# Weights of the linear attention and of two plain networks loaded, and some split, in the phase in front of their use

**Trace summary.** The page is one execution under the profiler, slowest core; times in us unless marked ns, Lnnn a source line. Parts: engine busy times, 40 slices in busy tenths (PEclk is TensorE's granted clock), DMA queues, the critical chain, the costliest instruction groups (busy, mean ns, idle before and its releaser), DMA issues. The chain is left out here.

```text
span 3884.5 us, 189323 instructions
## 1 busy us (share of the span) xinstructions
PE 3664.8 (94%) x70910; PEld 2936.8 (76%) x70910; DVE 3139.0 (81%) x9411; ACT 2885.5 (74%) x8517; POOL 2454.0 (63%) x2552
## 2 busy tenths in 40 slices
PE   6769999999999999999999999999999999899997
PEld 3458888678887788876888868888688886466665
DVE  5778888788887788877888878888788887666667
ACT  4658888578886688875888848888488885677775
POOL 2647777477774677755777647777377772455553
PEclk8879999999999999999999999999999999899997
DMA  1013333233333233332333323333233331100000
GB/s 42 6 38 84 81 81 82 62 81 81 81 80 79 64 82 81 81 88 52 82 82 81 82 60 81 80 82 82 60 85 81 81 82 43 35 1 0 0 0 28
DMA packets 305289, 245.99 MB, mean 63 GB/s; under 512 B 74485, under 2 KB 299860, under 8 KB 304340
## 3 DMA queue, kind: packets, MB, share of 16 engines
q1 hardware_dynamic: 305108, 243.72, 24.8%
HBM read 24.54 MB, written 2.12 MB: 7 GB/s over the span
## 5 line engine op out<-in xcount | busy, mean ns | idle before, releaser
L1220 POOL TENSOR_TENSOR wa_t<-wa_t,wa_rn 128x512 f32<-128x512 f32 x768 | 786.4, 1045 | 280.3 <-DVE wa_rn L1048 277.4
L880 ACT ACTIVATE wa_pb<-wa_sc,wa_nm 128x64 f32<-128x64 f32 x3072 | 672.6, 330 | 365.4 <-DVE wa_nm L1070 337.9
L1226 POOL TENSOR_TENSOR wa_t<-wa_t 128x512 f32<-128x512 f32 x384 | 496.9, 1294 | 402.5 <-DVE wa_t L1024 402.2
L1022 DVE TENSOR_TENSOR wa_t<-wa_pj,wa_ctab 128x512 f32<-128x512 f32 x768 | 528.1, 688 | 206.0 <-PE wa_ta L624 136.2
L45 PE MATMUL wa_pj<-lw_wqkv_high,wa_xhigh 128*128 128x512 f32 x1152 | 531.9, 462 | 36.1 <-DVE wa_t L1024 17.9
L863 ACT ACTIVATE wa_sq<-wa_pj 128x512 f32<-128x512 f32 x768 | 486.4, 635 | 60.2 <-PE wa_pj L47 57.9
L1235 POOL TENSOR_TENSOR wa_t<-wa_t 128x512 f32<-128x512 f32 x384 | 490.9, 1278 | 0.0
L47 PE MATMUL wa_pj<-lw_wqkv_high,wa_xlow 128*128 128x512 f32 x1152 | 459.5, 399 | 0.0
L46 PE MATMUL wa_pj<-lw_wqkv_low,wa_xhigh 128*128 128x512 f32 x1152 | 456.9, 397 | 1.3 <-issue 1.3
L1030 DVE TENSOR_REDUCE wa_raw<-wa_sq 128x16 f32<-128x1024 f32 x384 | 449.4, 1170 | 0.0
L683 PE MATMUL wa_ob<-wa_oT,lw_wo 128*128 128x128 f32 x3120 | 418.1, 277 | 2.9 <-DVE wa_on L1082 2.7
(11 more groups left out here) (287 smaller groups left out, 8626.8 us busy)
## 6 DMA issues: line engine op xcount, KB each, us to landing
wa_vv<-wa_vt SPq DMA_DIRECT2D x2304, 65.0 KB
wa_vv<-wa_vt SPq DMA_DIRECT2D x1152, 32.5 KB
lw_wqkv<-L_ffn_Wqkv SPq DMA_DIRECT2D x6, 1536.0 KB, 6.2
lw_xs<-yT SPq DMA_DIRECT2D x96, 64.0 KB
lw_fs<-yT SPq DMA_DIRECT2D x48, 128.0 KB
lw_xs<-yT SPq DMA_DIRECT2D x96, 63.8 KB
lw_fs<-yT SPq DMA_DIRECT2D x96, 63.8 KB
lw_wo<-L_ffn_Wo SPq DMA_DIRECT2D x6, 512.0 KB, 4.2
```

The costliest lines, as they stand in the source:

```text
L880: last = nc.scalar.activation(pb[:, u.par(2), p, e, :], SC[:, e, p * KEYS:(p + 1) * KEYS], ACT.Exp, bias=nm[:, u.par(2), e, p:p + 1])
L1022: nc.vector.tensor_tensor(t1[:, b, j], x, table(ctab, slice(0, HD)), ALU.mult)
L1220: nc.gpsimd.tensor_tensor(here, here, rn[:, u.par(1), j * HG:(j + 1) * HG].unsqueeze(2).broadcast_to((128, HG, HD)), ALU.mult).then_inc(s. ...
L1226: nc.gpsimd.tensor_tensor(t1[:, b, 0], t1[:, b, 0], t2[:, b, 0], ALU.add).then_inc(s.qadd_done, 1)
```

**Old kernel.**

- time, median of three: 3890.16 us
- profiled execution, its own time: 3886.54 us
- its span: 3884.5 us
- TensorE matmuls busy: 3664.8 us (94%)
- VectorE busy: 3139.0 us (81%)
- ScalarE busy: 2885.5 us (74%)
- GpSimd busy: 2454.0 us (63%)
- mean granted TensorE clock: 0.975 of full speed

**Reference program.**

```python
h = _layernorm(x) * (1 + ca) + sa
x = x + ga * _L0_attn_ref(h, ...)   # linear attention, then a plain network on its output:
    # a = _ln(out, ga, ba); h = a + (gelu(a @ W1 + b1) @ W2 + b2); return h + x      W1 128x512, W2 512x128
h = _layernorm(x) * (1 + cb) + sb
x = x + gb * _L0_ffn_ref(h, ...)    # six layers of local attention (16 heads, windows of 32) and gated networks
h = _layernorm(x) * (1 + ca) + sa   # ca, sa, cb, sb, ga, gb of the second layer from here on
x = x + ga * _L1_attn_ref(h, ...)   # multi-query attention with a relative bias
h = _layernorm(x) * (1 + cb) + sb
x = x + gb * _L1_ffn_ref(h, ...)    # plain network: gelu(h @ w1 + b1) @ w2 + b2
```

**Modification.** Two classes hold the weights of a linear attention and of a network, with memory and semaphores that outlive a phase. The 22 loads of the linear attention are issued in n0 behind the loads of x of groups 2 to 7 (two, then four at a time). The seven loads of m0 are issued when the linear attention starts, and GpSimd splits w1 and w2 there in four operations, at the ends of turns 1 to 4. Those of m1 are issued when n3 starts and split by GpSimd in n3. In the networks the loads and weight splits are gone. Of the diff the allocations and the names of semaphores are left out.

```diff
-LA_POOL = [("rA", 0), ("rV", 0), ("y", 5), ("vt", 1), ("r2", 3)]
+LA_POOL = [("rA", 0), ("rV", 0), ("y", 5), ("vt", 1), ("r2", 3), ("split", 0)]
...
+class LinearWeights:
+
+
+    def __init__(self, nc, ctx, w):
+        sb = lambda n, s, d=F32: ctx.enter_context(nc.sbuf_tensor("la_" + n, s, d))
+        self.wqkv = sb("wqkv", [128, 3, D])
+        self.wf = sb("wf", [128, 2, D])
+        self.vec = sb("vec", [128, 11])
+        self.gvb = sb("gvb", [128, 2, D])
+        self.hmask = sb("hmask", [128, D])
+        self.hsel = sb("hsel", [128, HEADS])
+        self.hprobe = sb("hprobe", [128, HEADS])
+        self.hselT = sb("hselT", [HEADS, 128])
+        self.loaded = nc.alloc_semaphore("la_loaded")
+        self.pairs = [(self.wqkv[:, n, :], v) for n, v in enumerate((w.Wq, w.Wk, w.Wv))]
+        self.pairs += [(self.wf[:, n, :], v) for n, v in enumerate((w.Wfq, w.Wfk))]
+        self.pairs += [(self.vec[:, n:n + 1], v.unsqueeze(1)) for n, v in enumerate(
+            (w.bq, w.bk, w.bv, w.gq, w.betaq, w.gk, w.betak, w.bfq, w.bfk, w.ga, w.ba))]
+        self.pairs += [(self.gvb[:, n, :], v.unsqueeze(0).broadcast_to((128, D))) for n, v in enumerate((w.gv, w.betav))]
+        self.pairs += [(self.hmask[:, :], w.c_hmask), (self.hsel[:, :], w.c_hsel), (self.hprobe[:, :], w.c_hprobe),
+                       (self.hselT[:, :], w.c_hselT)]
+
+    def load(self, sp, n):
+
+        for dst, src in self.pairs[max(4 * n - 10, 0):max(4 * n - 6, 0)]:
+            sp.dma_start(dst, src).then_inc(self.loaded, 16)
+
+
+def linear_attention(nc, g, w, lw, later):
 
     yT, ident = g.yT, g.ident
     with ExitStack() as ctx:
         sb = lambda n, s, d=F32: ctx.enter_context(nc.sbuf_tensor("la_" + n, s, d))
         ps = lambda n: ctx.enter_context(nc.psum_tensor("la_" + n, [128, GRP], F32))
-        sem = phase_semaphores(nc, ctx, "la_")
+        sem = phase_semaphores(nc, ctx, "la_", [lw.loaded])
...
             @block.sync
             def _(sp):
-                for n, v in enumerate((w.Wq, w.Wk, w.Wv)):
-                    sp.dma_start(wqkv[:, n, :], v).then_inc(s.loaded, 16)
-                for n, v in enumerate((w.Wfq, w.Wfk)):
-                    sp.dma_start(wf[:, n, :], v).then_inc(s.loaded, 16)
-                for n, v in enumerate((w.bq, w.bk, w.bv, w.gq, w.betaq, w.gk, w.betak, w.bfq, w.bfk, w.ga, w.ba)):
-                    sp.dma_start(vec[:, n:n + 1], v.unsqueeze(1)).then_inc(s.loaded, 16)
-                for n, v in enumerate((w.gv, w.betav)):
-                    sp.dma_start(gvb[:, n, :], v.unsqueeze(0).broadcast_to((128, D))).then_inc(s.loaded, 16)
-                for dst, v in ((hmask, w.c_hmask), (hsel, w.c_hsel), (hprobe, w.c_hprobe), (hselT, w.c_hselT)):
-                    sp.dma_start(dst[:, :], v).then_inc(s.loaded, 16)
+                later.load(sp, 0)
 
             ALL_LOADED = 16 * 22
 
             @block.tensor
             def _(pe):
-                pe.wait_ge(s.loaded, ALL_LOADED)
+                pe.wait_ge(lw.loaded, ALL_LOADED)
...
-                spelled(LA_POOL, dict(rA=deviations_qk, rV=deviations_v, vt=values, r2=deviations2, y=residual))
+                spelled(LA_POOL, dict(rA=deviations_qk, rV=deviations_v, vt=values, r2=deviations2, y=residual,
+                                      split=lambda u: later.split(pool, u.at, None)))
...
+class NetworkWeights:
+
+
+    def __init__(self, nc, ctx, tag, zero, w1_d, b1_d, w2_d, b2_d):
+        sb = lambda n, s, d=F32: ctx.enter_context(nc.sbuf_tensor(tag + n, s, d))
+        parts = ("high", "low")
+        self.w1 = sb("w1", [128, MLP])
+        self.w2 = sb("w2", [128, MCH, D])
+        self.b1 = sb("b1", [128, MCH])
+        self.b2 = sb("b2", [128, 1])
+        self.w1p = [sb("w1_" + n, [128, MLP], F32R) for n in parts]
+        self.w2p = [sb("w2_" + n, [128, MCH, D], F32R) for n in parts]
+        self.w1_d, self.b1_d, self.w2_d, self.b2_d = w1_d, b1_d, w2_d, b2_d
+        self.loaded, self.w1_split, self.w2_split = (nc.alloc_semaphore(tag + n) for n in ("loaded", "w1_split", "w2_split"))
+        self.nc, self.zero = nc, zero
+
+    def load(self, sp, n):
+
+        if n > 0:
+            return
+        sp.dma_start(self.w1[:, :], self.w1_d).then_inc(self.loaded, 16)
+        for j in range(MCH):
+            sp.dma_start(self.b1[:, j:j + 1], self.b1_d[j * 128:(j + 1) * 128].unsqueeze(1)).then_inc(self.loaded, 16)
+        sp.dma_start(self.w2[:, :, :], self.w2_d.rearrange("(j p) n -> p j n", p=128)).then_inc(self.loaded, 16)
+        sp.dma_start(self.b2[:, :], self.b2_d.unsqueeze(1)).then_inc(self.loaded, 16)
+
+    def split(self, pool, n, out_done):
+
+        nc = self.nc
+        if n == 1:
+            pool.wait_ge(self.loaded, 16 * (3 + MCH))
+            nc.gpsimd.tensor_tensor(self.w1p[0][:, :], self.w1[:, :], self.zero.broadcast_to((128, MLP)), ALU.add).then_inc(self.w1_split, 1)
+        if n == 2:
+            pool.wait_ge(self.w1_split, 1)
+            nc.gpsimd.tensor_tensor(self.w1p[1][:, :], self.w1[:, :], self.w1p[0][:, :].bitcast(F32),
+                                    ALU.subtract).then_inc(self.w1_split, 1)
+        if n == 3:
+            nc.gpsimd.tensor_tensor(self.w2p[0][:, :, :], self.w2[:, :, :], self.zero.unsqueeze(2).broadcast_to((128, MCH, D)),
+                                    ALU.add).then_inc(self.w2_split, 1)
+        if n == 4:
+            pool.wait_ge(self.w2_split, 1)
+            nc.gpsimd.tensor_tensor(self.w2p[1][:, :, :], self.w2[:, :, :], self.w2p[0][:, :, :].bitcast(F32),
+                                    ALU.subtract).then_inc(self.w2_split, 1)
+
+
+def plain_mlp(nc, tag, g, src, nw, gate, skip=None, out_d=None):
...
-            @block.sync
-            def _(sp):
-                sp.dma_start(w1[:, :], w1_d).then_inc(loaded, 16)
-                for j in range(MCH):
-                    sp.dma_start(b1[:, j:j + 1], b1_d[j * 128:(j + 1) * 128].unsqueeze(1)).then_inc(loaded, 16)
-                sp.dma_start(w2[:, :, :], w2_d.rearrange("(j p) n -> p j n", p=128)).then_inc(loaded, 16)
-                sp.dma_start(b2[:, :], b2_d.unsqueeze(1)).then_inc(loaded, 16)
-                if out_d is not None:
+            if out_d is not None:
+                @block.sync
+                def _(sp):
...
-                nc.vector.tensor_copy(w1p[0][:, :], w1[:, :]).then_inc(w1_split, 1)
-                dve.wait_ge(w1_split, 1)
-                nc.vector.tensor_tensor(w1p[1][:, :], w1[:, :], w1p[0][:, :].bitcast(F32), ALU.subtract).then_inc(w1_split, 1)
...
-                    if u.at == 0 and u.loop is None:
-                        pool.wait_ge(loaded, 16 * (3 + MCH))
-                        nc.gpsimd.tensor_tensor(w2p[0][:, :, :], w2[:, :, :], g.zero.unsqueeze(2).broadcast_to((128, MCH, D)),
-                                                ALU.add).then_inc(w2_split, 1)
-                        pool.wait_ge(w2_split, 1)
-                        nc.gpsimd.tensor_tensor(w2p[1][:, :, :], w2[:, :, :], w2p[0][:, :, :].bitcast(F32),
-                                                ALU.subtract).then_inc(w2_split, 1)
...
-        layernorm_modulate(nc, "n0_", g, g.yT, mod(0, 1), mod(0, 0), from_dram=a["L0_attn_x"])
         w = pick("L0_attn_")
-        with nc.sbuf_tensor("aT", [128, TOK], F32) as g.aT:
-            linear_attention(nc, g, w)
-            plain_mlp(nc, "m0_", g, g.aT, w.W1, w.b1, w.W2, w.b2, mod(0, 2), skip=g.yT)
+        with ExitStack() as outer:
+            g.aT = outer.enter_context(nc.sbuf_tensor("aT", [128, TOK], F32))
+            network = NetworkWeights(nc, outer, "m0_", g.zero, w.W1, w.b1, w.W2, w.b2)
+            with ExitStack() as inner:
+                linear = LinearWeights(nc, inner, w)
+                layernorm_modulate(nc, "n0_", g, g.yT, mod(0, 1), mod(0, 0), from_dram=a["L0_attn_x"], load=linear.load)
+                linear_attention(nc, g, w, linear, network)
+            plain_mlp(nc, "m0_", g, g.aT, network, mod(0, 2), skip=g.yT)
...
-        layernorm_modulate(nc, "n3_", g, g.yT, mod(1, 4), mod(1, 3))
         w = pick("L1_ffn_")
-        plain_mlp(nc, "m1_", g, g.yT, w.w1, w.b1, w.w2, w.b2, mod(1, 5), out_d=out)
+        with ExitStack() as outer:
+            network = NetworkWeights(nc, outer, "m1_", g.zero, w.w1, w.b1, w.w2, w.b2)
+            layernorm_modulate(nc, "n3_", g, g.yT, mod(1, 4), mod(1, 3), load=network.load, split=network.split)
+            plain_mlp(nc, "m1_", g, g.yT, network, mod(1, 5), out_d=out)
```

More of the change, by code:

```diff
@@ L1314 @@
     1), ("s2", 0), ("ao", 3), ("kx", 2), ("g2", 0), ("nb2", 4), ("n0", 0), ("w", 1), ("n1", 0), ("nb", 0), ("st2", 3)]
-LA_POOL = [("rA", 0), ("rV", 0), ("y", 5), ("vt", 1), ("r2", 3)]
-def linear_attention(nc, g, w):
+LA_POOL = [("rA", 0), ("rV", 0), ("y", 5), ("vt", 1), ("r2", 3), ("split", 0)]
[22 more added lines that the diff above has]
+def linear_attention(nc, g, w, lw, later):
     yT, ident = g.yT, g.ident
@@ L1323, in linear_attention @@
```

(26 more changed lines are left out.)

**Effect.** The edit hardly moved the run time (-0.42%).

With the change the kernel takes 3872.78 us (median of five runs, 3871.15 to 3875.89) against 3890.16 us (median of five, 3886.91 to 3891.97). The ratio is 0.9958, with a 95% interval from 0.9943 to 0.9972: 16 us less, between 11 and 22.

What follows compares the result with a forecast made beforehand. The prediction took no engine's rate as the bound where the change acts, but TensorE's waits for weights at three phase starts. 12.8 + 4.3 + 4.3 = 21.4 us, less 1.5, gave 3890.16 - 20 = 3870 us (3861 to 3878).

Steps and rivals of the forecast that it cites:

- The step on the linear attention: At the linear attention's start only the barrier is left to wait for: 57.09 - 44.3 = 12.8 us go.
- The step on the networks: At each of two network starts only the input's split is left to wait for: 7.2 - 2.9 = 4.3 us go.
- The 2.9 us: At a network's start TensorE still waits for GpSimd's input split, 1.24 + 1.47 us, with gaps about 2.9 us.
- The charge of 1.5 us for delays: For 22 added issues in the first layernorm and GpSimd's splits in the linear attention and last layernorm: 1.5 us lost.
- The strongest way to be wrong that the forecast named: Input loads held up 11 us by 22 issues, GpSimd's splits costing twice 5.4 us: 3890 us, or some 3892 with contention.
- the forecast's sum of 21.4: Gain at three phase starts before delays: 12.8 us in the linear attention and 4.3 us in each of two networks.
- 20 us forecast: Net gain over the whole kernel: 21.4 us less 1.5 us for delays, from 3890.16 to 3870 us.

**Why the prediction was right.**

**The main cause.** The kernel is faster because TensorE no longer stands still at three phase starts until weights have landed and, in the networks, been split. With the linear attention's 22 loads alone moved into the layernorm in front, the time fell by 12.0 us; with the weights of the two networks alone loaded and split early, by 7.4 us; with all, by 16.3 us (10.9 to 22.2). Over three profiles of the kernel before and two of the changed one, TensorE's first matmul came 12.4 us earlier within its phase in the linear attention, and 4.6 and 4.7 us earlier in the networks.

**The step on the linear attention: 12.8 us.** The forecast took everything between the phase's start and the first matmul as waiting for loads. That held: the phase went from 132.4 to 120.6 us, that is 11.8 us less, of which the start gave 12.4, and 0.6 us came back behind it. The cause of these 0.6 us stays open. The stretch behind the first matmul took 119.8 to 120.2 us in the kernel before and 120.6 to 120.7 in the changed one, but 121.8 with this phase's loads early and no split in it, and 120.7 with the splits in it and its loads not early; so neither the early loads nor GpSimd's splits can be named as the one cause. TensorE spent 14.0 to 14.4 us of it at half clock, 1.2 GHz, in the kernel before and 14.7 to 14.9 in the changed one.

**The step on the networks: twice 4.3 us.** The forecast left GpSimd's split of the first input as the next wait, 2.9 us, and took the first network as equal to the last. That was the wait that was left: the first matmul comes 2.5 us behind the start in both, behind GpSimd's second pass. The 2.9 us were reckoned from means over all groups, 1.24 and 1.47 us; the first group's passes took 1.05 and 1.27, and so each start gave some 0.35 us more than forecast. (The first network's weights load in the linear attention, not in a layernorm as the forecast had it.) The first network is 4.7 us shorter, the last 5.1. The last one's additional 0.4 us lie behind its first matmul, and they go with the early splits: that stretch took 56.2 us in the three profiled executions whose kernels split the weights early, and 56.6 to 56.7 in all others, among them the kernel with all loads early and the splits put back. The granted clock over the whole phase rose from 0.87 to 0.94, first before and then after the change (stretch, us, busy us of each engine, granted clock, share and rate of transfers):

```profile
...
core 0: us, PE busy (x) PEld busy (x) DVE busy (x) ACT busy (x) POOL busy (x), PEclk, DMA share, GB/s
3820.64:3884.50 63.86, 50.87 (x224) 40.76 (x224) 47.81 (x66) 38.99 (x65) 24.52 (x18) 0.87 0.15 42
...
```

```profile
...
3815.23:3874.00 58.77, 50.31 (x224) 40.03 (x224) 46.01 (x64) 38.95 (x65) 20.22 (x16) 0.94 0.12 36
...
```

Most of that rise is the wait that is gone, which stood at 0.50. Behind the first matmul the clock rose from 0.92 to 0.96, or from 8.9 us at half clock to 5.0. That this is the cause of the 0.4 us was not tried.

**Which part of the change does it.** The prediction did not separate loads from splits. With all loads early and the splits put back where they were, the networks took 52.4 and 59.7 us against 51.9 and 58.8: within the two phases the early splits are worth 1.5 us of the 9.8, the loads the rest. The whole kernel was no slower with the splits put back: 3868.54 us, where the full change took 3869.83 on the same chip. Here a split of the weights cost little where it ran beside the split of the input that TensorE needed anyway.

**The charge of 1.5 us for delays.** The forecast took 1.5 us off its 21.4 for the first layernorm, whose queue now carries 22 more issues, and for GpSimd. The first layernorm took 24.6 us before and 24.4 after: the loads of x were issued as buffers came free, the weights went into the gaps, and the one new wait of VectorE for x was 0.18 us in the first profile and 0.42 in the second. That the loads of x land ahead of their use held for VectorE alone; TensorE's transposes waited for them before the change too, up to 1.8 us at a time. The last layernorm, with four more operations on GpSimd, took 28.2 us both times. What came back was 0.6 us in the linear attention, and 0.4 us in the layernorm n1 (30.6 us wherever the networks load for themselves, 31.0 wherever they don't), which nobody had reckoned with; n1 spent 24.3 to 25.1 us at half clock in the first case and 27.1 to 27.5 in the second, and why stays open. So the layernorms in question gave nothing back, and 1.0 us came back elsewhere: the size of the charge was about right, its places were not, and the larger give-back, below, had no term at all. The strongest way to be wrong that the forecast named, that the queue or GpSimd would give all back, did not come about.

**What was missed: 20 us forecast, 16 to 17 measured.** The changed phases and n1 add up to 21.3 us less, by the profiles (0.1 + 11.8 + 4.7 - 0.4 + 0 + 5.1). That this meets the forecast's sum of 21.4 so closely is partly luck: the networks gave 1.2 us more than forecast and the linear attention 1.0 less. The runs show less, and the profiles show where: in the local layers, 3050 us of instructions that the change does not touch and for which the forecast put nothing. They took 3048.8, 3050.3 and 3052.3 us in three executions of the kernel before, 3058.6 and 3053.1 us in two of the changed one, and 3049.5 to 3051.0 us in three kernels with parts of the change. Two things are mixed in this.

One part differs from execution to execution. The first five of the six layers took from 2546.4 to 2552.5 us over all eight profiles, and the two executions of the changed kernel, with 2552.5 and 2547.1, span nearly all of that. Part of it goes with the clock that TensorE is granted where one layer ends and the next begins: in five of the eight profiles, one of them of the kernel before, one pass of the layers' loop begins with 13.7 us at 1.2 GHz, and there it is the longest, 508.9 to 510.3 us against 505.6 to 508.3 for the others; which pass it is changes from one execution to the next, with the same program too (it began at 2291.9 us in one execution of the changed kernel and at 1274.8 in the other). The Trainium skill, page "TensorE: Matmul & The Clock Gate", section "Part 1: The HAM clock gate", states that the gate's timing runs on its own and does not start anew with a kernel; two executions of one program that meet it in different passes fit that. The sum of half-clock time does not price the local layers, though: with the linear attention's loads alone they spent 64 us at half clock, 14 more than in the first profile of the kernel before, and took 0.7 us longer.

The other part repeats. The sixth layer took 505.0 us in both executions of the changed kernel and 499.2 to 501.5 in the six other profiles. Against the mean of the kernel before, 500.5, that is 4.5 us more, and 21.3 - 4.5 = 16.8 us is about what the runs show. Some 1.4 us of it are a slower pace of its groups, 0.23 us more for each of six; all three kernels with early splits show it, and in them ScalarE's squares in this layer take 662 instead of 651 ns. TensorE spent 6.8 and 10.2 us of this layer at half clock in these two executions, and at most 3.4 in the six others. Why the same instructions are slower there, and what makes up the other 3 us, stays open; two profiles of the full change are few, and the interval of the ratio holds the full 21 us as well as 11.

**What to carry to other kernels.**

Where every phase begins with its own loads behind a barrier, look in the timeline for the time between the phase's first issue and its first product, and subtract what the next input needs anyway; here this gave 12.4 us and about 4.6 us twice. Moving the loads was most of it; small preparations may stay where they are if another wait covers them. Before explaining the rest of a small gain, profile the same program twice: here 3050 us of unchanged work moved by up to 5.5 us between two executions. Then compare them piece by piece: what is the same in both, as the 505.0 us of the sixth layer here, need not be chance, even where no edit touches it.

**What the runs showed of the hardware.**

- A copy on VectorE from float32 to the matmul's float32 form, 128x512 in SBUF, took 0.43 us when it began ahead of an operation of GpSimd, which then took 1.28 us; it took 1.31 us when GpSimd's operation had begun 0.02 us earlier, and that one took 1.04, as it does with VectorE idle. The copy ended 0.29 us after GpSimd's operation. The Trainium skill, page "SBUF — State Buffer", section "SBUF: two separate sides", states that GpSimd and a VectorE operation that uses two ports share a port pair, which the one that starts first holds for its whole instruction; in both orders of these traces the one that began second was the one that took longer. That the copy ran in a two-port mode is not shown by a trace.
- SyncE issued 22 loads of 0.5 to 64 KB 0.5 us apart, and the wait at the phase's start was mostly these issues: 10.6 of 12.8 us from the first to the last, and 2.2 us from the last issue to the first matmul.
